# New order of preparation and routing in an attention, state-space and expert-mixture kernel

**Trace summary.** One profiled execution on the slowest core, in us unless ns is written; L12 is line 12 of the kernel. 1 busy time (PEld: TensorE's weight loads), 2 busy tenths in 40 slices (PEclk: granted clock), 3 DMA queues, 4 the chain that ended last, 5 costly groups with the idle time before them and its releaser, 6 DMA issues.

```text
span 1132.8 us, 16497 instructions
## 1 busy us (share of the span) xinstructions
PE 1093.9 (97%) x4969; PEld 884.5 (78%) x4969; DVE 841.3 (74%) x1756; ACT 530.5 (47%) x1127; POOL 537.5 (47%) x588
## 2 busy tenths in 40 slices
PE   7999999999999999999999999999999999998498
PEld 5787877878888888888888888888888888886375
DVE  6963498799888888778357777776777657699584
ACT  4221056556555555533464444444444444356462
POOL 3700445345444544411266666665765632177253
PEclk8999999999999999999999999999999999999699
DMA  8211368977876787432429767766876541025991
GB/s 292 84 53 59 52 153 211 218 194 190 204 179 185 190 192 195 140 87 99 76 73 203 193 187 202 187 191 171 213 185 177 179 161 38 1 76 161 323 398 66
DMA packets 199351, 182.26 MB, mean 161 GB/s; under 512 B 17873, under 2 KB 144881, under 8 KB 199299
## 3 DMA queue, kind: packets, MB, share of 16 engines
q1 hardware_dynamic: 178658, 140.21, 48.3%
q10 hardware_dynamic: 17280, 31.46, 7.9%
q0 software_dynamic: 3360, 9.97, 2.4%
HBM read 141.73 MB, written 41.68 MB: 162 GB/s over the span
## 4 chain that ended last, share of the span: by engine, by line
PE 80%; DVE 8%; POOL 4%; DMA 3%; issue 3%; SPq 1%; ACT 1%; POOLq 0%; ACTq 0%; DVEq 0%
PE bank L644 39%; PE bank L783 28%; PE bank L1040 4%; PE bank L837 3%; PE bank L652 1%; PE bank L1026 1%; DMA stage<-in_L_xattn_hW_dram 1%; DVE h L1527 1%; DMA stage<-in_L_ffn_expert_w_dram 1%; DMA spectra<-in_ctx_dram 1%; PE bank L987 1%; PE bank L678 1%; POOL hl_C L2023 1%; PE bank L1045 1%; POOL hl_B L2039 1%
## 5 line engine op out<-in xcount | busy, mean ns | idle before, releaser
L1187 ACT ACTIVATE probs<-bank,nbias 128x512 f32<-128x512 f32 x128 | 88.1, 688 | 242.3 <-DVE nbias L1650 242.1
L783 PE MATMUL bank<-hl_F,probsT 128*128 128x512 f32 x768 | 190.4, 397 | 0.6 <-issue 0.4
L783 PE MATMUL bank<-hl_A,probsT 128*128 128x512 f32 x768 | 190.4, 396 | 0.0
L644 PE MATMUL bank<-hl_B,hl_D 128*128 128x512 f32 x768 | 185.7, 391 | 1.8 <-POOL hl_B L2039 1.4
L1645 DVE TENSOR_REDUCE mx<-bank 128x1 f32<-128x512 f32 x128 | 88.0, 687 | 133.9 <-PE bank L644 133.9
L644 PE MATMUL bank<-hl_C,hl_D 128*128 128x512 f32 x768 | 185.3, 390 | 0.0
L783 PEld LDWEIGHTS bank<-hl_F,probsT 128*128 128x128 f32 x768 | 144.1, 188 | 35.4 <-issue 0.8
L783 PEld LDWEIGHTS bank<-hl_A,probsT 128*128 128x128 f32 x768 | 144.1, 188 | 34.3 <-POOL hl_A L2032 0.2
L644 PEld LDWEIGHTS bank<-hl_B,hl_D 128*128 128x128 f32 x768 | 143.7, 188 | 34.1 <-issue 2.3
L644 PEld LDWEIGHTS bank<-hl_C,hl_D 128*128 128x128 f32 x768 | 144.1, 188 | 31.7 <-issue 0.3
L2032 POOL TENSOR_TENSOR hl_F<-stage,hl_F 128x512 fp32r<-128x512 f32 x64 | 84.7, 1323 | 162.2 <-ACT hl_F L1152 162.1
(11 more groups left out here) (419 smaller groups left out, 1862.6 us busy)
## 6 DMA issues: line engine op xcount, KB each, us to landing
p_rows<-probs ACTq DMA_DIRECT2D x120, 256.0 KB, 3.1
stage<-in_ctx_dram SPq DMA_DIRECT2D x112, 256.0 KB, 3.2
spectra<-in_ctx_dram SPq DMA_DIRECT2D x64, 256.0 KB, 5.9
xb<-in_ctx_dram SPq DMA_DIRECT2D x64, 256.0 KB, 5.9
resid<-p_rows SPq DMA_DIRECT2D x240, 64.0 KB, 2.1
h<-p_rows SPq DMA_DIRECT2D x120, 64.0 KB, 2.5
obB<-p_rows SPq DMA_DIRECT2D x120, 64.0 KB, 2.0
stage<-in_L_ffn_expert_w_dram SPq DMA_DIRECT2D x6, 1024.0 KB, 6.9
```

Source lines behind the costliest of these rows:

```text
L644: last = nc.tensor.matmul(dst, lhs[:, a, t, k * P:(k + 1) * P], rhs[:, c, t, :], start=(t == 0 and (a, c) == PASSES[0]), stop=(t == T - 1 ...
L783: last = nc.tensor.matmul(obank[u % 2][:], probsT[u % 2][:, a, j, :], nat[b][par][:, c, j, :], start=(j == 0 and (a, c) == PASSES[0]), sto ...
L1187: nc.scalar.activation(dst, src, ACT.Exp, bias=nbias[:, q:q + 1], scale=SCALE, accum_out=rsum[:, q:q + 1]).then_inc(probs_ready, 1)
```

**Starting point.**

| | before |
|---|---|
| median of three runs | 1136.09 us (1134.95 to 1138.33) |
| the profiled execution | 1134.54 us, span 1132.8 us |
| TensorE busy | 1093.9 us (97%) |
| VectorE, ScalarE, GpSimd busy | 841.3, 530.5, 537.5 us |
| TensorE busy, 0 to 20 / 20 to 40 / 40 to 60 us | 11.57 / 19.69 / 17.56 us |
| granted clock in the same stretches | 0.83 / 1.00 / 0.91 |
| TensorE busy, 1030 to 1040 / 1040 to 1050 / 1050 to 1060 / 1060 to 1070 us | 7.41 / 8.92 / 3.47 / 2.47 us |

**Computes.**

```python
x = x + xattn(layernorm(x), ctx)      # ctx: 2 x 8192 x 512
x = x + ssm(layernorm(x))             # one state-space layer, by FFT in the reference
x = x + ffn(layernorm(x))             # one expert of 8 per token

def xattn(hist, comb):                # h, c, q, k, v: linear layers
    q = lin(lin(hist, hW, hb), qW, qb)
    k = lin(lin(comb, cW, cb), kW, kb); v = lin(lin(comb, cW, cb), vW, vb)
    a = softmax(q @ k.T / sqrt(512)) @ v
    return lin(a + q, oW, ob)

def ffn(t):
    sel = argmax(softmax(t @ gate_w + gate_b))
    return t @ expert_w[sel] + expert_b[sel]
```

**Patch.** In the preparation the history weight comes in four loads, each with its own semaphore; the key product is moved ahead of the transposes of xT1 on TensorE, and its two halves ahead of those of xT1 on ScalarE and VectorE; GpSimd waits for the first norm before it takes the lo part of the context weight, and for the second before it builds its table of sines. In the tail, expert weight 3 is loaded before weight 4 and rounded between two row sums; the lo part of the first gated half goes from GpSimd to VectorE; GpSimd makes its routing masks from the lane numbers in two operations, and splits weight 0 before it adds the output bias of the second batch. The routing fills the slots of the eight experts' own groups first, from the rank alone, and those of the spare groups after it; the expert bias is split behind it. The turned logits of batch 0 no longer wait for batch 1, and the tokens of group 1 are turned inside group 0's products. The diff, cut to its core:

```diff
-PREP_JOBS = (tiles("qWT", "x_to_q", "xT0") + ["vectors"] + tiles("kWT", "q0", "xT1", "q_to_ctx", "q1", "qc0", "vWT", "qc1")
+PREP_JOBS = (tiles("qWT", "x_to_q", "xT0") + ["vectors"] + tiles("kWT", "q0", "q_to_ctx", "xT1", "q1", "qc0", "vWT", "qc1")
              + tiles("ctx_to_v", "oWT") + ["key_row.0", "key_row.1", "x_bias", "key_bias"] + tiles("ctx_to_x", "qo0")
...
-             + ["logits@0"] + tiles_at(1, "ffnT")[2:] + ["logits@1", "logit_columns", "ranks", "slots"] + MIX_JOBS)
+             + ["logits@0"] + tiles_at(1, "ffnT")[2:] + ["logits@1", "logit_columns", "ranks", "slots.0", "slots.1"] + MIX_JOBS)
...
-LOADS = [("hW", 1), ("oW", 0)]
+LOADS = [("oW", 0)]
...
+            def load_tiles(dst, src, landed):
+                for t in range(T):
+                    sp.dma_start(dst[:, t], src[:, t]).then_inc(landed[t], 16)
+
...
-            load("hW", matrix(hW))
+            load_tiles(stage[1], matrix(hW), in_h)
...
             fixed_load(2)
+            fixed_load(3)
             fixed_load(4)
             store_x(0)
-            fixed_load(3)
             fixed_load(5)
...
                 products("q0.#", hlC, hlD)
+                split_of("cW")
+                evacuated_from("kWT.3")
+                products("q_to_ctx.#", hlF, hlE)
                 row_transposes("xT1.#", resid0, ROWS["x1"])
-                split_of("cW")
-                products("q_to_ctx.#", hlF, hlE)
                 evacuated_from("xT1.3")
...
                     turn_ffn(1, t)
-                gate_logits(1, 2)
-                turn_logits()
+                turn_logits(0)
+                gate_logits(1, 1)
+                turn_logits(1)
                 rank_tokens()
-                place_tokens()
+                place_tokens("slots.0", 1, 0, E)
+                place_tokens("slots.1", 2, E, E)
                 turn_tokens(0)
                 for g in range(GROUPS):
-                    if g + 1 < GROUPS:
+                    if 0 < g < GROUPS - 1:
                         turn_tokens(g + 1)
...
-            def turn_logits():
-                dst = open_bank("logit_columns")
-                for b in range(B):
-                    evacuated_from(f"logits@{b}")
-                    for k in range(T):
-                        col = (b * T + k) * E
-                        last = nc.tensor.transpose(dst[:, col:col + E], logitT[b][:, k * P:(k + 1) * P], ident[0:E, 0:E])
-                last.then_inc(filled, 1)
+            def turn_logits(b):
+                dst = open_bank("logit_columns") if b == 0 else bank_of("logit_columns")
+                evacuated_from(f"logits@{b}")
+                for k in range(T):
+                    col = (b * T + k) * E
+                    last = nc.tensor.transpose(dst[:, col:col + E], logitT[b][:, k * P:(k + 1) * P], ident[0:E, 0:E])
+                if b == 1:
+                    last.then_inc(filled, 1)
...
-            def place_tokens():
-
-                pe.wait_ge(ranked, 1)
-                dst = open_bank("slots")
+            def place_tokens(job, count, first, width):
+
+                pe.wait_ge(ranked, count)
+                dst = open_bank(job)
...
-                    last = nc.tensor.matmul(dst[:, 0:2 * E], place[:, n, :], numbered[:, n, :], start=(n == 0), stop=(n == B * T - 1))
+                    last = nc.tensor.matmul(dst[:, 0:width], place[:, n, :], numbered[:, n, first:first + width],
+                                            start=(n == 0), stop=(n == B * T - 1))
...
+                    if g == 0 and t == 0:
+                        turn_tokens(1)
...
-                act.wait_ge(in_stage[1], LANDED["hW"])
-                for k in range(T):
+                for k in range(T):
+                    act.wait_ge(in_h[k], 16)
...
                 round_kept(evacuated, EVAC["q0.0"] - 1, qT[0], hlA)
+                round_in_squares_order("q_to_ctx.#", hlB)
                 round_rows("xT1.#", hlD)
...
                 nc.scalar.activation(dtv[:], vecs[:, 28:32], ACT.Exp).then_inc(ssm_exp, 1)
-                round_in_squares_order("q_to_ctx.#", hlB)
                 round_kept(evacuated, EVAC["q1.0"] - 1, qT[1], hlF)
...
                 weights(2)
-                for t in range(2, T):
-                    sum_rows(t)
+                sum_rows(2)
+                weights(3)
+                sum_rows(3)
                 means()
-                weights(3)
                 turned_ffn(0, range(T))
...
                 keep_and_split("q0", lambda k: queries(0, k), qT[0], hlA)
+                lo_in_squares_order("q_to_ctx.#", hlB)
                 lo_rows("xT1.#", hlD)
...
                 last.then_inc(kbias_ready, 1)
-                lo_in_squares_order("q_to_ctx.#", hlB)
                 keep_and_split("q1", lambda k: queries(1, k), qT[1], hlF)
...
+                nc.vector.tensor_tensor(numbered[:, :, 0:E], hits.bitcast(F32), of_token(token), ALU.mult)
...
-                nc.vector.tensor_reduce(rank, hit_value, AX_X, ALU.add)
+                link(nc.vector.tensor_reduce(rank, hit_value, AX_X, ALU.add))
+                place_at(rank)
...
-                nc.vector.tensor_tensor(above, rank.unsqueeze(2).to_broadcast([P, B * T, SPARE]),
-                                        limits.unsqueeze(1).to_broadcast([P, B * T, SPARE]), ALU.is_ge)
...
+                filled_by(dve, "slots.0")
+                nc.vector.tensor_scalar(gather_rows[:, 0:E], bank_of("slots.0")[:, 0:E], float(FAR), float(TOKENS - 1),
+                                        ALU.add, ALU.min).then_inc(indexed, 1)
+                nc.vector.tensor_scalar(scatter_rows[:, 0:E], bank_of("slots.0")[:, 0:E], float(FAR), None, ALU.add).then_inc(evacuated, 1)
+                link(nc.vector.tensor_tensor(above, rank.unsqueeze(2).to_broadcast([P, B * T, SPARE]),
+                                             limits.unsqueeze(1).to_broadcast([P, B * T, SPARE]), ALU.is_ge))
...
-                nc.vector.scalar_tensor_tensor(lane, over, -float(P), rank, ALU.mult, ALU.add)
-                link(nc.vector.tensor_tensor(hit_value, hits.bitcast(F32), extra.unsqueeze(1).to_broadcast([P, B * T, E]), ALU.mult))
-                nc.vector.tensor_tensor(count, over, own, ALU.subtract)
+                link(nc.vector.scalar_tensor_tensor(lane, over, -float(P), rank, ALU.mult, ALU.add))
+                nc.vector.tensor_tensor(hit_value, hits.bitcast(F32), extra.unsqueeze(1).to_broadcast([P, B * T, E]), ALU.mult)
+                link(nc.vector.tensor_tensor(count, over, own, ALU.subtract))
...
-                link(nc.vector.tensor_tensor(hit_group, group.unsqueeze(2).to_broadcast([P, B * T, 2 * E]),
-                                             numbers.unsqueeze(1).to_broadcast([P, B * T, 2 * E]), ALU.is_equal))
-                nc.vector.tensor_tensor(numbered, hit_group, token.unsqueeze(2).to_broadcast([P, B * T, 2 * E]), ALU.mult)
-                nc.vector.tensor_tensor(place, lane.unsqueeze(2).to_broadcast([P, B * T, P]),
+                link(nc.vector.tensor_tensor(hit_group, group.unsqueeze(2).to_broadcast([P, B * T, E]),
+                                             numbers[:, E:2 * E].unsqueeze(1).to_broadcast([P, B * T, E]), ALU.is_equal))
+                nc.vector.tensor_tensor(numbered[:, :, E:2 * E], hit_group, token.unsqueeze(2).to_broadcast([P, B * T, E]), ALU.mult)
+                place_at(lane)
+                choose_experts()
+                filled_by(dve, "slots.1")
+                nc.vector.tensor_scalar(gather_rows[:, E:GROUPS], bank_of("slots.1")[:, 0:SPARE], float(FAR), float(TOKENS - 1),
+                                        ALU.add, ALU.min).then_inc(indexed, 1)
+                nc.vector.tensor_scalar(scatter_rows[:, E:GROUPS], bank_of("slots.1")[:, 0:SPARE], float(FAR), None, ALU.add).then_inc(evacuated, 1)
+
+            def place_at(m):
+
+                nc.vector.tensor_tensor(place, m.unsqueeze(2).to_broadcast([P, B * T, P]),
...
-                choose_experts()
-                filled_by(dve, "slots")
-                nc.vector.tensor_scalar(gather_rows[:], bank_of("slots")[:, 0:GROUPS], float(FAR), float(TOKENS - 1),
-                                        ALU.add, ALU.min).then_inc(indexed, 1)
-                nc.vector.tensor_scalar(scatter_rows[:], bank_of("slots")[:, 0:GROUPS], float(FAR), None, ALU.add).then_inc(evacuated, 1)
...
                 gate_output(0, range(2, T))
-                outputs(1, range(1, 5))
+                outputs(1, range(1, 3))
+                for k in range(T):
+                    gated_lo(0, k)
+                outputs(1, range(3, 5))
                 outputs_lo(1)
...
-                split_expert_bias()
...
+                split_expert_bias()
...
-                pool.wait_ge(product_step, PRODUCTS * (TRIPS + 2))
-                whole = obB[:, 2 * P:3 * P]
-                chain(nc.gpsimd.memset(whole, 1.0))
-                nc.gpsimd.tensor_copy(ones, whole).then_inc(table_made, 1)
-                pool.wait_ge(table_made, 1)
```

(30 more changed lines are left out.)

**Effect.** New time over old: 0.9973, so close to no change.

| | before | changed |
|---|---|---|
| median | 1135.75 us (7 runs, 1134.95 to 1138.33) | 1132.5 us (7 runs, 1131.47 to 1133.44) |
| ratio | | 0.9973, 95% interval 0.996 to 0.9985 |
| the profiled execution | 1134.54 us, span 1132.8 us | 1132.09 us, span 1130.3 us |
| TensorE busy | 1093.9 us | 1095.2 us |

What follows compares the result with a forecast made beforehand. With TensorE busy 97% of the span, the prediction took only its idle or lower-clock stretches as able to pay. It summed 1136 - 2 (preparation) - 4.5 (tail) = 1129.5 us, range 1124.5 to 1134.0.

Steps and rivals of the forecast that it cites:

- the preparation, which was to give 2 us: Before the attention: four loads, GpSimd's waits and the earlier key product, less bare transposes and split, net gain 2 us.
- TensorE can gain only in the preparation and near the routing: Whole kernel: TensorE is busy 97% of the span, so only its idle or lower-clock stretches can pay.
- the history weight in four loads ends the first product 2 us sooner: Preparation's start: three tiles are split while the last still travels, so the product ends about 2 us sooner.
- GpSimd's wait takes stalls off the norms, 2 us of it visible: Preparation, VectorE's norm chains: the first norm's saving hides behind the product, some 2 us show for the second.
- transposes and split then stand bare for 3.6 us, with a net gain of 2 us: Ahead of q1: xT1 transposes and their split, together near 3.6 us, stand bare; the preparation still gains 2 us.
- its way to slower: Bare transposes drop the clock, GpSimd's late table and stored rows delay; preparation loses 6 us, tail gains 2: 1140 us.
- The premise, that the key product has to move ahead of the transposes to use its earlier weight: Preparation: moved ahead, the key product starts on kWT's lo halves about 4 us sooner, near 41 us instead of 46.
- The gated half on VectorE 0.5 us: Tail: the first gated half's lo split costs VectorE near 2.5 us, takes about as much stall away; 0.5 us gained.
- weight 3 sooner 2 us: Tail, before the gate logits: expert weight 3 loaded and rounded sooner cuts ScalarE's and TensorE's waits, gaining 2 us.
- The mask straight after the rank saving 2.9 us: Routing: the placement mask comes straight after the rank, so near 2.9 us of TensorE's 4.86 us wait go.
- the stored rows take 1 back: Routing: the gathers also wait for the normalized rows to be stored, which may take 1 us back.
- The tail's 4.5 us: Near the kernel's end: gated half, weight 3 and routing, less the wait for stored rows, net 4.5 us.

**Why the prediction was right in direction and twice too large.**

The main cause: the whole gain of 3.1 us comes, by the times, from the tail, and the preparation, which was to give 2 us, gives none, because moving the key product ahead of the xT1 transposes makes TensorE wait right before q1 and run q1 at the lower clock. The tail's part alone ran at 0.9961 (0.9948 to 0.9973) of the time before, the preparation's part alone at 1.0008 (0.9994 to 1.0023), and the whole change with only the old product order put back at 0.9932 (0.9915 to 0.9948), 1127.7 us instead of 1132.5: the new order costs 4.8 us (4.7 by the ratios). The rest of the preparation pays: the four loads and GpSimd's waits, in the old order, add 3.3 us by the middle values (0.9932 beside 0.9961).

- That TensorE can gain only in the preparation and near the routing: right. From 125 us to the products near 974 us the two executions differ by 1 us, which is no more than executions differ in that stretch anyway (below).
- That the history weight in four loads ends the first product 2 us sooner: 1.4 us. The last lo half ended at 12.26 us instead of 13.62. VectorE took up these lo halves at 9.77 us, straight behind those of the query weight, though ScalarE began their hi halves at 8.67.
- That GpSimd's wait takes stalls off the norms, 2 us of it visible: right. A Newton step of the first norm took 1.20 us beside GpSimd's split and 0.16 us without it, and the second norm's four normalized tiles 1.92 us instead of 3.23. The key product's weight was ready 3.8 us sooner, where 4 were forecast; 1.8 of that stood already at the start of q0, the other 2.0 came behind it. The Trainium skill, SBUF — State Buffer, "Who interferes with whom", tells of a port pair that VectorE and GpSimd share as an exclusive lock, on which a VectorE instruction with two SBUF inputs contends with a GpSimd instruction that reads SBUF; the trace agrees for the step of 1.20 us, which reads two operands and took about as long as one of GpSimd's tiles (5.03 us for four).
- That transposes and split then stand bare for 3.6 us, with a net gain of 2 us: the step that failed. The bare stretch was 3.8 us, near the forecast, but the sum left out the clock. It fell to 1.2 GHz behind a wait of 2.06 us, and q1 took 12.77 us instead of 11.04, which gave the gain back. The forecast had this in its way to slower and not in its sum. With that wait filled by products that nothing reads, q1 took 11.18 us and the kernel 1130.5 us.
- The 2 us do not follow from the forecast's own figures either: a key product 4 or 5 us sooner (41 instead of 46), less 3.6 us bare, leaves 0.4 to 1.4. That q1 did start 1.8 us sooner, 56.42 against 58.19, was in part luck: the key product started 4.6 us sooner and in this execution also ran at the full clock, 11.16 us instead of 12.27, which the forecast did not count and which three of five executions with the new order did not have.
- The premise, that the key product has to move ahead of the transposes to use its earlier weight, was wrong as well: the old order would have kept the gain. With it the transposes run while VectorE still takes the lo halves of kWT, and counted from the start of q0 the key product starts only 0.7 us later (14.0 us against 13.3), with no bare stretch behind it.
- The gated half on VectorE 0.5 us and weight 3 sooner 2 us: right together. From the last three gate projections, which start near 990 us, to batch 1's turned logits it took 55.70 us instead of 57.86, so 2.2 us. By stretches, 0.4 us came before the block of 48 products that starts near 1022 us (31.99 us instead of 32.40), 2.7 us from there to the first gate logits, and 0.9 us were lost behind them, where batch 1's logits come in one product instead of two halves.
- The mask straight after the rank saving 2.9 us, of which the stored rows take 1 back: the other step that failed. The slots' rows came 3.5 us sooner after the logits and the stores took 0.9 us of it. But the first gather, started 2.6 us sooner, took 7.32 us to the turn of its tokens instead of 4.73, since weights 6 and 7, 2 MB whose loads are issued at 1051.92 us, were still in flight. With these loads held back it took 4.66 us. Tokens were turned 17.14 us after the logits, 17.13 before: by the trace this term is nothing, not 1.9 us.
- The tail's 4.5 us: the tail alone measured 4.4 us (3.1 to 5.9). The size stands by the times, but not by these terms, and so is in part luck. From the same product near 990 us to the end, two executions with the old tail took 141.4 and 141.6 us, four with the whole new tail 139.2 to 140.2: 1.1 to 2.4 us. Some 2 to 3 us of the tail's timed gain are thus not located. Executions differ by as much elsewhere. With the four loads the first product took 12.51 to 12.80 us in five profiled executions and 13.81 in a sixth, the key product in the new order took 11.15 to 12.77, and from the value weight's transposes to the product near 990 us the eight profiled kernels took 909.1 to 912.5 us. Which part of the tail carries the remainder stays open.

**What to carry to other kernels.**

A product moved ahead of a short step leaves that step bare: look at what it hid behind, and price the wait that appears at the clock that comes after it, not only at its own length. Moving work behind a later input pays only if something fills the gap that it leaves; here nine products of no use took 1.6 us off the product behind them, and the old order beat both. A gather that starts sooner can gain nothing if it meets loads that were timed for its old place; here it did, and holding those loads back moved the wait to the weights queued behind them.

**What the runs showed of the hardware.**

- A wait of 2.06 us ahead of q1 brought the granted clock down, to 0.50 to 0.54 over 2 us, in each of the four profiled executions that had it; q1 then took 12.77 to 12.81 us instead of 11.04. A wait of 2.13 to 2.15 us ahead of the key product did so in three executions (12.76 or 12.77 us) and not in two others of the same code (11.15 and 11.16). The same gap can be free or cost 1.6 us. The Trainium skill, TensorE: Matmul & The Clock Gate, "What's actually happening", gives 1.2 GHz as the level of an idle TensorE; the granted 0.50 of the rows is that level, here after waits of 2 us.
- An indirect gather of 128 rows of 4 KB took 4.66 us from its start to the turn of its tokens with the loads of weights 6 and 7 held back, and 7.32 us beside those two loads of 1 MB.
